# Summing the scan's products step by step, with products of zeros placed on TensorE at two spots

**Profiler page.** How to read it: one execution, slowest core, us unless ns; L and a number is a source line. 1 busy time by engine, 2 the same in 40 slices (tenths; PEclk the granted TensorE clock), 3 DMA queues, 4 the chain that set the end, 5 groups by cost and what they waited for, 6 DMA issues and landing times. The chain is left out here.

```text
span 13110.8 us, 89637 instructions
## 1 busy us (share of the span) xinstructions
PE 9397.3 (72%) x27880; PEld 2806.4 (21%) x27880; DVE 8523.6 (65%) x7942; ACT 4359.4 (33%) x5374; POOL 7716.2 (59%) x3710
## 2 busy tenths in 40 slices
PE   7677767767676777767767677777767767676777
PEld 1112122121221212122121221212122121221212
DVE  2376766667666676766667666676666667666676
ACT  1233333423333233333423333233333423333233
POOL 0373755737566473756737566473756737566473
PEclk9676767767677776767767677776767767677776
DMA  0341432424234241432424234241432424244241
GB/s 13 92 121 53 120 99 70 119 65 108 81 97 124 51 116 55 120 102 71 118 66 107 82 96 125 50 114 57 120 102 70 119 65 111 79 101 120 54 117 53
DMA packets 358663, 1181.05 MB, mean 90 GB/s; under 512 B 67483, under 2 KB 68747, under 8 KB 358023
## 3 DMA queue, kind: packets, MB, share of 16 engines
q1 hardware_dynamic: 331703, 1157.28, 34.8%
q10 hardware_dynamic: 24800, 15.62, 0.6%
q0 software_dynamic: 1520, 0.78, 0.0%
HBM read 1004.06 MB, written 156.02 MB: 88 GB/s over the span
## 5 line engine op out<-in xcount | busy, mean ns | idle before, releaser
L1227 POOL TENSOR_TENSOR arena<-arena 128x1024 f32<-128x1024 f32 x1536 | 3662.1, 2399 | 1805.9 <-PE ps L1009 1060.3
L1182 DVE TENSOR_TENSOR_SCAN arena<-ps,arena 128x1024 f32<-128x1024 f32 x1152 | 2630.8, 2284 | 860.6 <-ACT ps L1120 829.2
L1243 POOL TENSOR_TENSOR arena<-arena 128x1024 f32<-128x1024 f32 x1152 | 2717.6, 2359 | 692.5 <-DVE arena L1182 691.7
L1120 ACT ACTIVATE ps<-arena,v_na 128x1024 f32<-128x1024 f32 x1536 | 1716.8, 1118 | 3269.0 <-DVE arena L1182 1993.1
L1009 PE MATMUL ps<-arena,sel_y 128*32 128x512 f32 x6144 | 2000.7, 789 | 280.7 <-POOL arena L1243 280.7
L915 DVE TENSOR_REDUCE arena<-ps 128x1 bf16<-128x512 f32 x1632 | 1123.6, 688 | 1379.8 <-PE ps L698 1377.0
L698 PE MATMUL ps<-arena 32*128 32x512 bf16 x1632 | 775.8, 475 | 949.0 <-DVE arena L915 939.5
L723 PE MATMUL ps<-arena 33*128 33x512 f32 x3264 | 1125.4, 772 | 276.4 <-ACT arena L867 228.3
L867 ACT ACTIVATE arena<-ps 128x512 f32<-128x512 f32 x1632 | 879.3, 590 | 1076.5 <-PE ps L723 1076.5
L735 PE MATMUL ps<-arena 128*64 128x512 f32 x3264 | 1103.0, 761 | 3.5 <-ACT arena L867 3.5
L1172 DVE TENSOR_TENSOR_SCAN ps<-ps,arena 128x1024 f32<-128x1024 f32 x384 | 878.0, 2286 | 206.6 <-ACT ps L1120 199.6
(11 more groups left out here) (214 smaller groups left out, 11855.0 us busy)
## 6 DMA issues: line engine op xcount, KB each, us to landing
arena<-scan_dtu SPq DMA_DIRECT2D x770, 512.0 KB, 6.0
arena<-scan_dt SPq DMA_DIRECT2D x770, 512.0 KB, 4.7
arena<-scan_bc SPq DMA_DIRECT2D x260, 512.0 KB, 7.1
scan_dt<-arena SPq DMA_DIRECT2D x68, 512.0 KB, 8.0
scan_dtu<-arena SPq DMA_DIRECT2D x68, 512.0 KB, 4.8
scan_dt<-arena SPq DMA_DIRECT2D x68, 256.0 KB, 4.1
scan_dtu<-arena SPq DMA_DIRECT2D x68, 256.0 KB, 4.9
XN<-arena SPq DMA_DIRECT2D x204, 64.0 KB, 4.1
```

Of the source, the lines that this page charges most:

```text
L1120: nc.scalar.activation(ps[2][:], dtr[:, i // 2 % DTR, :], ACT.Exp, scale=v_na[:, at:at + 1]).then_inc(m_da, 1)
L1182: nc.vector.tensor_tensor_scan(step[:, i % NBUF, o], ps[2][:, o], step[:, i % NBUF, o], 0.0, ALU.mult, ALU.add).then_inc(m_h, 1)
L1227: pool.tensor_tensor(step[:, i % NBUF, :], dur[:, i // 2 % DUR, :], Bb[2 * (k // 2) + f], ALU.mult).then_inc(m_bu, 1)
L1243: pool.tensor_tensor(step[:, i % NBUF, :], step[:, i % NBUF, :], Cb[2 * (k // 2) + f], ALU.mult).then_inc(m_hcp, 1)
```

**Old kernel.**

| what | value |
|---|---|
| time, median of 3 runs | 13104.43 us (13101.72 to 13113.25) |
| the profiled execution: its time, its span | 13112.55 us, 13110.8 us |
| PE busy | 9397.3 us (72%) |
| DVE busy | 8523.6 us (65%) |
| POOL busy | 7716.2 us (59%) |
| ACT busy | 4359.4 us (33%) |
| mean granted clock of TensorE | 0.729 of full speed |
| from one mix's first projection to the next one's | 3499.31 to 4279.71 us |

**Reference program.**

```python
def step(h, inp):                                   # scan: 1024 tokens, 16 states per channel
    dtt, ut, bt, ct = inp
    dA = jnp.exp(dtt[..., None] * A)
    h = h * dA + (dtt * ut)[..., None] * bt[:, :, None, :]
    y = jnp.einsum('bkdn,bkn->bkd', h, ct)          # sums over the 16 states
    return (h, y)
...
y = _cross_merge(ys, H, W).reshape(B, D, H, W)
mu = jnp.mean(yc, axis=-1, keepdims=True)           # layer norm over channels, then gelu
var = jnp.mean((yc - mu) ** 2, axis=-1, keepdims=True)
...
zxbcdt = useq @ in_proj_w.T                         # mix: first the input projection
```

**Patch.** TensorE sums each step's product two steps later, both halves of the tokens together and between the front's two half steps of that scan step; before, it summed four steps at once, one half of the tokens in each of two following slots, behind the front's half steps. The semaphore m_y now counts steps, and those who wait for it (GpSimd's buffer reuse, VectorE's taking of a finished group) count accordingly; a finished group is taken two steps after its end, not five. Apart from that, products with a zero matrix (32 output columns, 512 columns of bfloat16 each) are issued on TensorE: 14 ahead of the last two sums, 5 behind them, and 16 between the last group norm's product and the mix's first projection. Their output is overwritten.

```diff
+        c_zero = sb("c_zero", [128, 32], BF16)
...
+                nc.vector.memset(c_zero[:], 0.0).then_inc(s_w, 1)
...
-        DTR, DUR, NBUF, LEAD, BATCH = 2, 3, 10, 3, 4
+        DTR, DUR, NBUF, LEAD = 2, 3, 10, 3
...
+        def keep_clock(n, at):
+            for _ in range(n):
+                nc.tensor.matmul(at[0:32, :], c_zero[:], c_identb[:].unsqueeze(1).to_broadcast([128, HALF // 128, 128]),
+                                 start=True, stop=True)
+
         def scan_pe(pe, front):
-            def sums(n, h):
-                if h == 0:
-                    wait_products(pe, BATCH * n + BATCH - 1)
-                g = STEPS[BATCH * n][0]
-                if h == 0 and g > 0 and BATCH * n == GROUP_END[g - 1] + 1:
+            def sums(i):
+                g, _, _, q, r, _ = STEPS[i]
+                wait_products(pe, i)
+                if g > 0 and i == GROUP_END[g - 1] + 1:
                     pe.wait_ge(m_ev, g)
-                fresh = {st[3] for st in STEPS[GROUP_END[g - 1] + 1 if g else 0:BATCH * n]}
-                for i in range(BATCH * n, BATCH * n + BATCH):
-                    _, _, _, q, r, _ = STEPS[i]
+                for h in range(2):
                     mm = nc.tensor.matmul(ps[3][32 * q:32 * q + 32, HALF * h:HALF * h + HALF], sel_y[:, r, :],
...
-                if h == 1:
-                    mm.then_inc(m_y, 1)
+                mm.then_inc(m_y, 1)
             for i in range(NSTEP):
                 next(front)
+                if i >= 2:
+                    sums(i - 2)
                 next(front)
-                if i > BATCH and (i - 1) % BATCH < 2:
-                    sums((i - 1) // BATCH - 1, (i - 1) % BATCH)
-            for h in range(2):
-                sums(NSTEP // BATCH - 1, h)
             pe.wait_ge(m_cl, 6)
+            keep_clock(14, bank(3))
+            for i in range(NSTEP - 2, NSTEP):
+                sums(i)
+            keep_clock(5, bank(3))
...
-                dve.wait_ge(m_y, GROUP_END[g] // BATCH + 1)
+                dve.wait_ge(m_y, GROUP_END[g] + 1)
...
-                    if i == GROUP_END[g_] + 5:
+                    if i == GROUP_END[g_] + 2:
                         taken(g_)
...
-                    pool.wait_ge(m_y, (i - NBUF) // BATCH + 1)
+                    pool.wait_ge(m_y, i - NBUF + 1)
...
                     norm_pe(pe, 3)
+                    keep_clock(16, bank(6))
                     mix_pe(pe)
```

More of the change, by code:

```diff
@@ L996, in wait_products @@
                 eng.wait_ge(m_hcv, products_by_vector(i))
+        def keep_clock(n, at):
+            for _ in range(n):
+                nc.tensor.matmul(at[0:32, :], c_zero[:], c_identb[:].unsqueeze(1).to_broadcast([128, HALF // 128, 128]),
+                                 start=True, stop=True)
         def scan_pe(pe, front):
-            def sums(n, h):
-                if h == 0:
-                    wait_products(pe, BATCH * n + BATCH - 1)
-                g = STEPS[BATCH * n][0]
-                if h == 0 and g > 0 and BATCH * n == GROUP_END[g - 1] + 1:
+            def sums(i):
+                g, _, _, q, r, _ = STEPS[i]
+                wait_products(pe, i)
+                if g > 0 and i == GROUP_END[g - 1] + 1:
                     pe.wait_ge(m_ev, g)
-                fresh = {st[3] for st in STEPS[GROUP_END[g - 1] + 1 if g else 0:BATCH * n]}
-                for i in range(BATCH * n, BATCH * n + BATCH):
-                    _, _, _, q, r, _ = STEPS[i]
+                for h in range(2):
                     mm = nc.tensor.matmul(ps[3][32 * q:32 * q + 32, HALF * h:HALF * h + HALF], sel_y[:, r, :],
-                                          step[:, i % NBUF, HALF * h:HALF * h + HALF], start=q not in fresh,
+                                          step[:, i % NBUF, HALF * h:HALF * h + HALF],
+                                          start=not any(st[0] == g and st[3] == q for st in STEPS[:i]),
                                           stop=not any(st[0] == g and st[3] == q for st in STEPS[i + 1:]))
-                    fresh.add(q)
-                if h == 1:
-                    mm.then_inc(m_y, 1)
+                mm.then_inc(m_y, 1)
             for i in range(NSTEP):
                 next(front)
+                if i >= 2:
+                    sums(i - 2)
                 next(front)
-                if i > BATCH and (i - 1) % BATCH < 2:
-                    sums((i - 1) // BATCH - 1, (i - 1) % BATCH)
-            for h in range(2):
-                sums(NSTEP // BATCH - 1, h)
             pe.wait_ge(m_cl, 6)
+            keep_clock(14, bank(3))
+            for i in range(NSTEP - 2, NSTEP):
+                sums(i)
+            keep_clock(5, bank(3))
             for src, ready, each, done, P in ((YA, m_ev, 0, m_mu, ps[0]), (SQR, m_sq, 2, m_va, ps[1])):
@@ L1279, in conv_pool @@
         def conv_pool(pool):
-            pool.wait_ge(m_y, NSTEP // BATCH)
+            pool.wait_ge(m_y, NSTEP)
             pool.wait_ge(m_ev, 4)
```

**Forecast.** The prediction took the scan, about 500 of 780 us per image, as a ring of four engines with none full; 12 + 14 + 4 = 30 us per image, 480 us for 16 images, gave 12,620 us, range 12,350 to 12,930 us.

**Effect.** Change in run time: -4.2%.

The changed kernel takes 12,566.95 us (median of 8 runs, 12,535.32 to 12,586.0) against 13,107.9 us before (8 runs, 13,083.35 to 13,130.67): a ratio of 0.9584, 95% interval 0.957 to 0.9597, 541 us less. The profiled execution took 12,491.99 us with a span of 12,490.2 us, less than any of those 8 runs, so its parts add up to more than the median's gain.

What follows compares the result with a forecast made beforehand.

Steps and rivals of the forecast that it cites:

- the mix: Start of the mix: zero products lift TensorE's clock, projections hold it, the dt product comes about 16 us earlier; 14 us per image.
- the scan: Scan: score products no longer stand behind a burst of sums, part of the row maxima's 72.0 us wait; 12 us per image.
- the tail: Tail: mean and variance products, 16.07 us as a chain, would halve at full clock; counted as 4 us per image.
- One step's sums lie under the recurrence of 2.28 us: Scan: one step's sums on TensorE lie under VectorE's recurrence of 2.28 us; basis of the 12 us per image.
- Most of GpSimd's 66.3 us will turn into a wait for VectorE: Scan: GpSimd's 66.3 us per image waiting for batched sums to free a buffer mostly becomes waiting for VectorE.
- The way to a slower kernel: Scan: sums hold TensorE's front back, 0.3 us more in each of 96 steps, no mix lift: 13,560 us; slower 0.09.

**Why the prediction was right in the sum and wrong in three of its steps.**

The time came out at 12,567 us, near the 12,620 us forecast and inside the range. Of the three terms of the sum, one held (the mix), one had the wrong source and half the size (the scan), and one was empty (the tail). That the sum came near is in part luck: the scan gave 12.8 us per image more than forecast, for another reason, and the tail 4 us less.

The main cause of the measured gain is the sums' new order in the scan: with it alone, without any zero products, the kernel took 12,759 us, 356 us less than the kernel before in the same group of runs (13,115 us). The zero products ahead of the mix brought 192 us more.

The largest thing that the new order lessens is a stall of VectorE that the prediction never saw. Three times per image VectorE takes a maximum over 128x16 bfloat16 values, with both operands in SBUF. In the kernel before it lasted up to 9.1 us, and it ended with one of GpSimd's products (one lasted 7.80 us and ended 0.03 us behind an unbroken run of products). The new order brought these maxima from 22.3 to 5.7 us per image in one pair of traces, in which the scan gained 24.8 us, and from 23.6 to 11.8 us in another, in which it gained 21.5 us. That the stall costs time is shown: with that maximum alone written as a reduction with one operand, 186 ns long, the kernel before gained 235 us, with all sums still batched. Why the new order shortens it is not shown. Pauses of GpSimd do not explain it: in the changed kernel 42 of the 51 maxima ended behind one product though GpSimd began the next without a pause. The Trainium skill, page SBUF — State Buffer, section "SBUF: two separate sides", states that a VectorE operation with two SBUF inputs and a GpSimd operation that reads SBUF take a shared port pair as an exclusive lock, and the loser blocks for the whole instruction of the other. The trace agrees that VectorE blocks, and the form with one input goes free; but 41 of the 51 maxima before the change lasted to the end of GpSimd's run, three products past the one that they met.

- *"What can come back is the part of the 72.0 us in which a score product stood behind a burst of sums", 12 us per image.* The 72.0 us are the wait of VectorE's row maxima, over the front's scores, for TensorE. This step failed. The scan gave 24.8 us per image, but that wait fell only from 72.9 to 67.6 us (mean of the 16 scans). The stall above, which the profile books as busy time of VectorE and not as a wait, fell by 16.6 us.
- *One step's sums lie under the recurrence of 2.28 us.* This step failed as well. The sums of one step are short enough, 2.14 us on the mean, but only 36% of their busy time lies under a recurrence, against 48% before. Their place matters all the same: with the sums moved behind both half steps of the front, and nothing else changed, the kernel took 12,839 us, 275 us more, although 53% of their time lay under a recurrence; what grew were VectorE's and ScalarE's waits for the front's products, by 168 and 303 us. How the 356 us divide between the stall, the place, the cost of the single sums and the clock was not separated.
- *Most of GpSimd's 66.3 us will turn into a wait for VectorE.* Right. GpSimd's wait for the sums fell from 1060 us in all to none, and its wait for VectorE grew from 692 to 1388 us. With GpSimd made to wait in groups of four steps again, 1329 us in all, and the rest of the change in place, the time stayed at 12,563 us: no gain shows for the removal of that wait.
- *14 us per image at the mix, once zero products lift the clock.* Right: 13.2 us in the trace, and 192 us in all when the zeros were taken out. VectorE's wait for the dt product, 11.54 us, went but for 1.31 us. That the projections hold the clock was true for 24 records; it was 0.50 again by the end of the 32 small dt products, so that the dt product came 13.2 us earlier and not about 16.
- *4 us per image in the tail, from the mean and variance products at full clock.* This step failed: 0. The mean products took 16.1 us at 0.50 in both kernels. The sums now end earlier, while four maxima of VectorE, 10.21 us, still set when the mean can begin; the idle time ahead of it grew from 4.84 to 8.00 us, and 5 zero products bridge none of it.
- *The way to a slower kernel, that sums in every step hold the front back and TensorE stays longer at the low clock.* It did not come about: the scan's mean clock rose from 0.73 to 0.89, and TensorE's busy share of the scan from 0.73 to 0.86, zeros or not. Holding the front back is a real cost, though: it is what the sums behind the half steps do.

**What to carry to other kernels.**

Look for instructions whose mean time is far above their size: the stall here was booked as busy time, 7018 ns for 16 elements per partition, and no list of waits showed it. A small VectorE operation with two SBUF operands took up to 9.1 us here beside GpSimd's products of 2.4 us each; with one operand it took 186 ns, so use such a form where there is one. And the longest wait on a page may be worth nothing: putting GpSimd's wait back left the time as it was. Where in-order work stands can matter more than how often it comes: the same sums half a step later cost 275 us, so try the place with a run of its own.

**What the runs showed of the hardware that was not expected.**

- In the kernel before, 41 of the 51 16-element maxima waited out a whole run of GpSimd's products (one took 7.80 us), and not only the product that they met. Seven, and 42 in the changed kernel, got in behind the first one, with no pause between the products. What decides stays open.
- The mix's projections ran at clock 0.50 before the change, with TensorE busy throughout; behind 5.39 us of zero products the first 24 records ran at 1.00. The Trainium skill, page TensorE: Matmul & The Clock Gate, Part 1, says that activity releases the throttle; the trace agrees for the zeros, and shows 23.68 us of projections without a gap, in the kernel before, that did not release it.
- At clock 1.00, 8 records of the batched sums took 1.92 us, and 4 records of a single step's sums take 1.90 us:

```profile
4154.67 1.92 PE L1009 MATMUL ps<-arena,sel_y 128*32 128x512 f32 x8
```

```profile
3229.53 1.90 PE L1015 MATMUL ps<-arena,sel_y 128*32 128x512 f32 x4
```

The first line is of the kernel before, run again, the second of the kernel after. Over the run the sums' busy time rose from 2000.7 to 3286.3 us with the same 6144 records. Four batched steps write two different groups of 32 output rows, the two halves of one step the same group; whether this is why the batched ones take half the time was not tried.
- The kernel before takes 12,841 us on one chip and 13,092 to 13,115 us in the other groups of runs. No trace of it was taken on the first, and the changed kernel did not run there, so what the change gains on such a chip is not known.
